# Gate product by token quarters, ranks carried in PSUM and a centred first layer, in a graph-attention layer with a routed feed-forward layer

## Chip, core and metric

One core of one Trainium2 chip. The metric is the device time of one execution in microseconds (us); the number of a kernel is the median of its runs. One execution was also recorded by the hardware profiler; all rows below are from it.

## What is computed

x holds 128 graphs of 128 nodes with 128 channels, adj an adjacency matrix for each graph. A graph-attention layer on the normalized x is added to x, then a feed-forward layer with eight experts, of which each token uses the one with the largest gate value:

```
h = feat @ W
logits = (h @ a_1).T + h @ a_2 + (h @ a_12) @ h.T
e = where(adj > 0, leaky_relu(logits, 0.2), -9e15)
h_out = feat @ W_1 + (softmax(e) @ feat) @ W_2
x = x + elu(h_out)                    # feat = layernorm(x)

H = gelu(layernorm(x) @ W1 + b1)      # 128 -> 512
probs = softmax(H @ Wg + bg)          # 8 experts
e = argmax(probs)
x = x + probs[e] * (H @ Wd[e] + bd[e])
```

## The kernel before

The program has two passes. In the **first pass** 32 groups of four graphs (512 tokens) go through a software pipeline of 39 slots. In slot t each engine works on several groups at once, `back(t, k, NG)` naming the group t - k: the layer norm and its transposes are one slot back (`d_norm`, `t_fT`), the logits two (`t_lg`), the softmax and h_out three (`t_pT`, `t_hout`), elu and the second statistics four (`d_elu`, `d_x2`), the hidden layer five (`d_norm2`, `t_xT`, `t_hid`), the gate six, and the routing seven (`d_route`, `send`). In the **second pass** 34 tiles of four times 128 rows are loaded sorted by expert, the hidden layer is computed again, and each row is multiplied with its expert's matrix and sent to its place.

The order of every engine is written by hand: the function `slot` of each engine's block lists its steps, and an engine works strictly down that list. Semaphores named in `names` tie the engines together; `after(eng, sem, g)` waits until group g has passed a step.

- The **hidden layer** (`hidden`, L536 to L538) takes three products of 128x512 for each of four chunks of 128 hidden channels: x and W1 are split in a high and a low part. Before, `t_hid` is called in two pieces, with the pair product of `t_g` (L466) and the transposes of `t_gate` (L580) between them. VectorE subtracts the mean and multiplies with the inverse deviation in four operations (L972, and L1136 in the second pass).
- The **gate** needs 8 values for each token. `t_gcol` (L567) multiplies each hidden chunk with its part of wg, the four chunks into four quarters of 32 partitions of one PSUM bank; ScalarE copies that bank to gS (L707), TensorE transposes it (L580), and VectorE adds the four quarters (L997). Then follow the maximum, the exponent's argument gd, and the one-hot choice hot (L1004 to L1020).
- **Ranks**: `t_rank` counts with fourteen small products how many earlier tokens of the group chose each expert, and the group's totals (L591 to L596). VectorE keeps the running totals in carry, adds them, picks the chosen one and turns it into a row number, desti (L1043 to L1054).
- **GpSimd** sends four blocks of 128 rows to their row numbers (L394), then computes the inverse deviations of two groups (`power`, L359 and L361) and the shift "below" of the first layer norm (L369, L371), for which the next slot's fn (L873) waits.
- **ScalarE** has exponents (L726, L735, L761) and gelu (L752) in two function tables, and a table load stands where the function changes.

After the last group VectorE works out which tile belongs to which expert (L1109 to L1127), and the second pass begins when all rows are in memory.

Of the kernel before, what the change touches and what calls it, by code (L numbers as in the profile page):

```python
# [5 lines left out]
F32 = mybir.dt.float32  # L6
# [45 lines left out]
def build(nc, x, adj, g_w, g_a1, g_a2, g_a12, g_w1, g_w2, f_w1, f_b1, f_wg, f_bg, f_wd, f_bd, rows, out):  # L52
# [11 lines left out]
    DEPTH1, DEPTH2 = 7, 4  # L64

    ctx = ExitStack()
    with ctx:
# [31 lines left out]
        carry_i = sb("carry_i", [P, NE], I32)
        carry = sb("carry", [P, NE])  # L100
        region0 = sb("region0", [P, NE])
        part_f = sb("part_f", [P, 1])
        part_i = sb("part_i", [P, 1], I32)
# [39 lines left out]
        gS = sb("gS", [P, 2, N])  # L143
        gsum = sb("gsum", [P, 2, TPG, NE])
# [9 lines left out]
        pos2 = sb("pos2", [P, 2, TPG, NE])  # L154
        dest = sb("dest", [P, 2, TPG])
# [32 lines left out]
        ps_gate = ps[:, B_TR, :].rearrange("p (t h e) -> p t e h", t=TPG, e=QUAD)[:, :, 0:NE, :]  # L188
        ps_rank = ps[:, B_SM, 128:128 + TPG * NE].rearrange("p (t e) -> p t e", e=NE)
        ps_tot = ps[:, B_SM, 192:192 + NE]  # L190

        def bank(b):
# [13 lines left out]
                 "gcol_ps", "gS_ok", "gate_ps", "gsum_ok", "gl_ok", "gmx_ok", "gd_ok", "gate_exp", "gs_ok", "prob_ok", "hit0", "hit1", "hmx_ok", "hot_ok",  # L206
                 "rank_ps", "pos_ok", "tok_ok", "tok_next", "carried", "pos_hot", "dest_ok", "desti_ok"]
# [52 lines left out]
        def _(sp):  # L260
            def load_weights(n):
# [53 lines left out]
        def _(pool):  # L315
# [13 lines left out]
            nc.gpsimd.iota(carry_i[:], pattern=[[REGION, NE]], base=0, channel_multiplier=0).then_inc(consts, 1)  # L329
            nc.gpsimd.iota(part_i[:], pattern=[[0, 1]], base=0, channel_multiplier=1).then_inc(consts, 1)  # L330
# [20 lines left out]
            pool.wait_ge(consts, 24)  # L351
# [32 lines left out]
            def send(t, tiles):  # L384
                g = back(t, 7, NG)
# [44 lines left out]
        def _(pe):  # L430
# [5 lines left out]
            pe.wait_ge(consts, 24)  # L436
# [9 lines left out]
            pe.wait_ge(setup_dve, 10)  # L446

# [47 lines left out]
            def t_pT(t):  # L495
# [4 lines left out]
                after(pe, S["gS_ok"], g, 3)  # L500
# [19 lines left out]
            def t_xT(t):  # L520
# [6 lines left out]
                after(pe, S["gsum_ok"], g, 2)  # L527
# [30 lines left out]
            def t_gcol(t):  # L558
# [6 lines left out]
                after(pe, S["gS_ok"], g, 1)  # L565
# [3 lines left out]
                m.then_inc(S["gcol_ps"], 1)  # L569

            def t_gate(t):

                g = back(t, 6, NG)
                if g is None:
                    return
                after(pe, S["gS_ok"], g)
                after(pe, S["xT_ok"], g, -1, last=NG)
                after(pe, S["xlo_ok"], g, -1, last=NG)
                for b in range(TPG):
                    m = nc.tensor.transpose(bank(B_TR)[:, b, :], gS[:, g.two, b * P:(b + 1) * P], ident[:])  # L580
                m.then_inc(S["gate_ps"], 1)

            def t_rank(t):
                g = back(t, 6, NG)
# [4 lines left out]
                after(pe, S["carried"], g, 1)  # L589
# [621 lines left out]
```

## Time and profile before

| | us |
|---|---|
| median of 3 runs (668.48 to 670.59) | 669.71 |
| the profiled execution | 669.13 |
| its span, first to last instruction | 667.4 |
| TensorE busy | 600.3 |
| VectorE busy | 503.4 |
| ScalarE busy | 439.8 |
| GpSimd busy | 387.7 |

The span holds a filling part up to about 92 us, a steady stretch of the first pass to 351 us, its emptying to about 418 us, and the second pass. GpSimd's busy time counts its own instructions and not the gaps between two transfers that it issues.

### The profile page before, as it was taken

The page shows a single profiled execution, that of the slowest core. Times are in us where ns is not written, and L with a number is a line of the kernel's source. Part 1 is how long each engine was busy: PE and PEld are TensorE (multiplying, and loading weights), DVE is VectorE, ACT ScalarE, POOL GpSimd, SP SyncE. Part 2 cuts the span into 40 slices and gives each one's busy share as a digit, 9 for nine tenths or more (in the row PEclk, how much of TensorE's full clock was granted, in tenths as well). Part 3 has the DMA queues.
Part 4 walks back from the last instruction along what each step waited for, and adds up shares of the span by engine and source line. Part 5 has one row for each costly group of instructions (what it writes and reads, how often), then busy time and mean ns, then how long its engine had stood idle before and what let it go on. Part 6 is the DMA issues. An engine that isn't in the chain of part 4 may idle for free.

```text
span 667.4 us, 16712 instructions
## 1 busy us (share of the span) xinstructions
PE 600.3 (90%) x4338; PEld 498.4 (75%) x4368; DVE 503.4 (75%) x2041; ACT 439.8 (66%) x876; POOL 387.7 (58%) x585
## 2 busy tenths in 40 slices
PE   3779999999999999999999750699999999999993
PEld 2568777777777777777777530599999899999993
DVE  4689999999999999999998735456565656656551
ACT  0469898989898989899999750444444444444350
POOL 4223766667676767576755445046656565656566
PEclk9999999999999999999999975799999999999998
DMA  5441313121212131222210002222323232232220
GB/s 131 101 153 35 90 54 93 54 90 56 89 57 89 58 88 57 85 61 83 65 53 31 24 26 79 53 62 77 82 74 84 74 85 77 78 81 75 79 60 27
DMA packets 66348, 47.88 MB, mean 72 GB/s; under 512 B 9143, under 2 KB 60855, under 8 KB 66258
## 3 DMA queue, kind: packets, MB, share of 16 engines
q1 hardware_dynamic: 56626, 29.15, 16.3%
q0 software_dynamic: 8480, 17.13, 7.9%
q8 instruction: 40, 0.66, 0.4%
q10 hardware_dynamic: 1152, 0.54, 0.3%
q14 instruction: 50, 0.41, 0.2%
HBM read 29.13 MB, written 18.17 MB: 71 GB/s over the span
## 4 chain that ended last, share of the span: by engine, by line
PE 46%; ACT 17%; DVE 17%; issue 13%; POOL 4%; DMA 1%; SPq 1%; POOLq 0%; ACTq 0%; DVEq 0%
PE ps L658 17%; ACT hT L752 8%; PE ps L536 7%; PE ps L538 6%; PE ps L537 6%; DVE fn L873 4%; ACT L761 4%; DVE pr L924 3%; ACT L752 3%; PE ps L502 3%; DVE rowb L944 3%; DVE rr L935 2%; PE ps L627 2%; POOL rows L394 2%; POOL out L421 1%
## 5 line engine op out<-in xcount | busy, mean ns | idle before, releaser
L394 POOL DMA_INDIRECT rows<-rowb,desti x128 | 129.0, 1008 | 112.1 <-DVE desti L1054 80.8
L421 POOL DMA_INDIRECT out<-xb,desti x136 | 132.8, 977 | 49.5 <-issue 49.2
L803 ACT ACTIVATE hT<-ps,b1f 128x512 f32<-128x512 f32 x136 | 88.7, 691 | 85.2 <-PE ps L538 85.2
L658 PE MATMUL ps<-wd,hT 128*128 x1088 | 126.9, 275 | 0.0
L658 PEld LDWEIGHTS ps<-wd,hT 128*128 128x128 f32 x1088 | 124.2, 192 | 0.1
L536 PE MATMUL ps<-xT_hi,w_hi 128*128 128x512 f32 x264 | 114.7, 434 | 6.8 <-ACT xT_hi L743 2.9
L537 PE MATMUL ps<-xT_hi,w_lo 128*128 128x512 f32 x264 | 105.4, 399 | 0.0
L538 PE MATMUL ps<-xT_lo,w_hi 128*128 128x512 f32 x264 | 105.3, 399 | 0.0
L1176 DVE SCALAR_TENSOR_TENSOR xb<-ps,rowb,xb 128x128 f32<-128x128 f32 x136 | 38.3, 345 | 73.4 <-PE ps L658 73.4
L752 ACT ACTIVATE hT<-ps,b1f 128x512 f32<-128x512 f32 x128 | 81.5, 695 | 0.9 <-PE ps L538 0.5
L536 PEld LDWEIGHTS ps<-xT_hi,w_hi 128*128 128x128 f32 x264 | 50.6, 192 | 22.6 <-issue 5.7
L538 PEld LDWEIGHTS ps<-xT_lo,w_hi 128*128 128x128 f32 x264 | 50.5, 191 | 12.5
L794 ACT CAST xT_hi<-ps 128x512 fp32r<-128x512 f32 x34 | 19.9, 586 | 57.5 <-PE ps L627 57.5
L537 PEld LDWEIGHTS ps<-xT_hi,w_lo 128*128 128x128 f32 x264 | 50.7, 192 | 7.8 <-issue 0.2
L752 ACT ACT_TABLE_LOAD x32 | 41.1, 1283 | 14.0 <-PE ps L538 14.0
L516 PE MATMUL ps<-f,pT 128*128 128x128 f32 x256 | 49.5, 275 | 0.0
L726 ACT ACTIVATE pr<-lg,nmax 128x128 f32<-128x128 f32 x128 | 49.4, 389 | 0.0
L515 PE MATMUL ps<-w1g,fT 128*128 128x128 f32 x256 | 49.4, 275 | 0.0
L1136 DVE TENSOR_SCALAR xn<-rowb 128x128 f32<-128x128 f32 x136 | 38.9, 351 | 7.2 <-DMA rowb<-rows 7.2
L515 PEld LDWEIGHTS ps<-w1g,fT 128*128 128x128 f32 x256 | 41.2, 191 | 3.7 <-issue 1.0
L418 POOL TENSOR_TENSOR turn<-half 1x1 f32<-1x1 f32 x34 | 7.2, 211 | 63.1 <-DVE xb L1176 63.0
L1147 DVE TENSOR_TENSOR xT_lo<-ps,xT_hi 128x512 fp32r<-128x512 f32 x34 | 23.5, 692 | 25.4 <-PE ps L627 14.8
(158 smaller groups left out, 1298.2 us busy)
## 6 DMA issues: line engine op xcount, KB each, us to landing
rowb<-rows SPq DMA_DIRECT2D x132, 66.0 KB, 1.9
xb<-x SPq DMA_DIRECT2D x32, 256.0 KB, 2.9
adjb<-adj SPq DMA_DIRECT2D x32, 256.0 KB
out<-xb,desti POOLq DMA_INDIRECT x136, 2.3
rows<-rowb,desti POOLq DMA_INDIRECT x128
bd_all<-L_ffn_bd SPq DMA_DIRECT2D x1, 512.0 KB, 5.7
rows<-padrow ACTq DMA_DIRECT2D x4, 66.0 KB, 1.7
rows<-padrow SPq DMA_DIRECT2D x4, 66.0 KB, 2.1
```

The lines of the kernel that those rows point to most:

```text
L394: nc.gpsimd.indirect_dma_start(rows[:, :], bass.IndirectOffsetOnAxis(desti[:, g.ring, b:b + 1], 0), rowb[:, g.ring, b, :], None, bounds_ch ...
L421: nc.gpsimd.indirect_dma_start(out_rows[:, :], bass.IndirectOffsetOnAxis(ctok[:, q.ring, b:b + 1], 0), cout[:, q.ring, b, :], None, bounds ...
L515: nc.tensor.matmul(bank(B_H)[:, b, :], fT[:, g.ring, b * P:(b + 1) * P], w1g[:], start=True, stop=False)
L516: m = nc.tensor.matmul(bank(B_H)[:, b, :], pT[:, g.two, b * P:(b + 1) * P], f2[:, g.ring, b, :], start=False, stop=True)
L536: nc.tensor.matmul(acc, w_hi, hi, start=True, stop=False)
L537: nc.tensor.matmul(acc, w_lo, hi, start=False, stop=False)
L538: return nc.tensor.matmul(acc, w_hi, lo, start=False, stop=True)
L658: m = nc.tensor.matmul(bank(B_Y + q.two)[:, b, :], chT[:, q.two, h, b * P:(b + 1) * P], wd[:, bass.ds(w * (NCH * C) + h * C, C)], start=(h ...
L726: nc.scalar.activation(pr[:, g.two, b, :], lg[:, g.two, b, :], ACT.Exp, bias=nmax[:, g.two, b:b + 1], accum_out=psumr[:, g.two, b:b + 1]). ...
L752: nc.scalar.activation(hT[:, g.two, h, :], ps[:, HID_BANK[h], :], ACT.Gelu, bias=b1f[:, h:h + 1]).then_inc(S["hid_ok"], 1)
L803: nc.scalar.activation(chT[:, q.two, h, :], ps[:, C_HID + h, :], ACT.Gelu, bias=b1f[:, h:h + 1]).then_inc(C_["hid"], 1)
L1136: m = V.tensor_scalar(cxn[:, q.two, b, :], crow[:, q.ring, b, 0:C], crow[:, q.ring, b, MEAN:MEAN + 1], crow[:, q.ring, b, RSTD:RSTD + 1], ...
```

## The change

- `t_gate` replaces `t_gcol`, the copy gS and the transposes. Each hidden chunk is multiplied in four products of 128 tokens; quarter q takes, of each of the four graphs, the 32 tokens from 32 q on, and the four chunks add up in PSUM. One VectorE transpose in 32x32 blocks then puts tokens on partitions.
- `t_rank` leaves the row numbers in PSUM for the whole pass. Each group first adds what the group before still owes (`onward`), then its own ranks; VectorE multiplies with hot and reduces straight to integers. A last `onward` gives the totals for the tables.
- W1 is multiplied by the centring matrix once, in slot 2 (`t_center`), after which `split_w1` reads it from PSUM. xn then needs only the inverse deviation, one operation over 512 columns, in both passes.
- One operation makes the masked choice from gd. All four chunks of `t_hid` stand in one block. ScalarE asks for gelu's table with an activation of one column (`a_table`) ahead of relu, and the gate's exponent comes after the four gelus, one slot earlier by group than before. VectorE's list is written in another order.

```diff
+            def t_center(t):
+                if t != 2:
+                    return
+                pe.wait_ge(w_loaded, 16 * 3)
+                nc.tensor.matmul(ps[:, B_HID + 1, :], center[:], w1f[:], start=True, stop=True).then_inc(setup_pe, 1)
...
-                for h in range(NCH):
-                    m = nc.tensor.matmul(ps[QUAD * h:QUAD * (h + 1), B_G, :], wg[:, h, :], hT[:, g.two, h, :],
-                                         start=True, stop=True)
...
-                for b in range(TPG):
-                    m = nc.tensor.transpose(bank(B_TR)[:, b, :], gS[:, g.two, b * P:(b + 1) * P], ident[:])
+                    tokens = hT[:, g.two, h, :].rearrange("p (t n) -> p t n", t=TPG)
+                    for q in range(P // QUAD):
+                        m = nc.tensor.matmul(ps_gate[QUAD * q:QUAD * (q + 1), :], wg[:, h, :],
+                                             tokens[:, :, QUAD * q:QUAD * (q + 1)], start=(h == 0), stop=(h == NCH - 1))
                 m.then_inc(S["gate_ps"], 1)
+            def onward(two, tiles):
+                nc.tensor.matmul(ps_rank[:, 0:tiles, :], rest[:], hot[:, two, 0:tiles, :], start=False, stop=False,
+                                 skip_group_check=True)
+                for a in range(1, TPG):
+                    n = min(tiles, TPG - a)
+                    m = nc.tensor.matmul(ps_rank[:, 0:n, :], ones_bf[:], hot[:, two, a:a + n, :], start=False, stop=True,
+                                         skip_group_check=True)
+                return m
...
             def slot(t):
-                t_gcol(t)
+                t_f2(t)
+                t_center(t)
                 t_xT(t)
-                t_f2(t)
+                t_gate(t)
                 t_lg(t)
                 t_fT(t)
                 t_pT(t)
-                t_hid(t, (0,))
-                t_hid(t, (1,))
+                t_hid(t, range(NCH))
                 t_g(t)
-                t_gate(t)
-                t_hid(t, (2, 3))
                 t_hout(t)
                 t_rank(t)
...
-                a_gate(t)
                 a_expm(t)
                 a_exp(t)
                 a_xT(t)
-                a_gS(t)
+                a_table(t)
                 a_relu(t)
+                a_pT(t)
                 a_fT(t)
-                a_pT(t)
-                a_gelu(t, (0, 1))
+                a_gelu(t, range(NCH))
+                a_gate(t)
                 a_gT(t)
-                a_gelu(t, (2, 3))
...
-                dve.wait_ge(w_loaded, 16 * 3)
-                V.tensor_copy(w1_hi[:], w1f[:]).then_inc(w1_parts, 1)
+                dve.wait_ge(setup_pe, 4)
+                V.tensor_copy(w1_hi[:], ps[:, B_HID + 1, :]).then_inc(w1_parts, 1)
...
-                for b in range(TPG):
-                    m = V.tensor_scalar(xn2[:, g.two, b, :], rowb[:, g.ring, b, 0:C], rowb[:, g.ring, b, MEAN:MEAN + 1],
-                                        rowb[:, g.ring, b, RSTD:RSTD + 1], ALU.subtract, ALU.mult)
-                m.then_inc(S["xn_ok"], 1)
+                V.tensor_tensor(xn2[:, g.two], rowb[:, g.ring, :, 0:C],
+                                rowb[:, g.ring, :, RSTD:RSTD + 1].to_broadcast([P, TPG, C]), ALU.mult).then_inc(S["xn_ok"], 1)
...
-                    V.tensor_reduce(gsum[:, g.two], ps_gate, AX.X, ALU.add).then_inc(S["gsum_ok"], 1)
+                    V.transpose(glT[:, g.two].rearrange("p t e -> p (t e)"), ps_gate).then_inc(S["glT_ok"], 1)
```

Three places show what moves. TensorE at the head of a slot, first before, then after; xn is the input of the hidden layer, hT its output, f2 the product for the attention sum:

```order
L567 MATMUL ps<-hT,wg 32x512 x4
L529 MATMUL ps<-ident,xn 128x128 x4
L477 MATMUL ps<-w2g,fT 128x128 x4
L489 MATMUL ps<-maskb,far 128x512
L491 MATMUL ps<-fT,gT 128x128 x4
```

```order
L480 MATMUL ps<-w2g,fT 128x128 x4
L531 MATMUL ps<-ident,xn 128x128 x4
L571 MATMUL ps<-hT,wg 32x128 x16
L492 MATMUL ps<-maskb,far 128x512
L494 MATMUL ps<-fT,gT 128x128 x4
```

The gate product moved from the first place to the third, behind f2 and the transposes of xn, and has sixteen parts.

ScalarE through one slot, first before, then after; ge is the gate's exponent, ex and pr are the exponents of elu and softmax, scrap is the one-column activation:

```order
L761 ACT_TABLE_LOAD
L761 ACTIVATE ge<-gd 128x32
L735 ACTIVATE ex<-ps 128x512
L726 ACTIVATE pr,psumr<-lg,nmax 128x128 x4
L743 CAST xT_hi<-ps 128x512
L707 COPY gS<-ps 128x512
L715 ACTIVATE relu<-ps 128x512
L683 COPY fT<-ps 128x512
L699 COPY pT<-ps 128x512
L752 ACT_TABLE_LOAD
L752 ACTIVATE hT<-ps,b1f 128x512 x2
L691 COPY gT<-ps 128x512
```

```order
L764 ACT_TABLE_LOAD
L764 ACTIVATE ge<-gd 128x32
L697 COPY gT<-ps 128x512
L733 ACTIVATE ex<-ps 128x512
L724 ACTIVATE pr,psumr<-lg,nmax 128x128 x4
L741 CAST xT_hi<-ps 128x512
L756 ACT_TABLE_LOAD
L756 ACTIVATE scrap<-b1f 128x1
L713 ACTIVATE relu<-ps 128x512
L705 COPY pT<-ps 128x512
L689 COPY fT<-ps 128x512
L750 ACTIVATE hT<-ps,b1f 128x512 x4
```

The table load for gelu stands ahead of relu, gS is gone, gT follows the gate's exponent, and the four gelus stand together.

VectorE around the layer norms and the routing, first before, then after; rr and rowb are the two steps of elu:

```order
L972 TENSOR_SCALAR xn<-rowb 128x128 x4
L1043 TENSOR_TENSOR pos<-ps,carry 128x32
L1030 TENSOR_REDUCE gs<-ge 128x4
L1047 TENSOR_TENSOR carry<-ps,carry 128x8
L1048 TENSOR_TENSOR pos<-pos,hot 128x32
L873 TENSOR_SCALAR fn<-xb,below,rstd 128x128 x4
L1051 TENSOR_REDUCE dest<-pos 128x4
L1033 RECIPROCAL rowb<-gs 128x4
L935 SCALAR_TENSOR_TENSOR rr<-ps,xb 128x512
L1054 CAST desti<-dest 128x4
L944 SCALAR_TENSOR_TENSOR rowb<-ex,rr 128x4x128
```

```order
L973 TENSOR_TENSOR xn<-rowb 128x512
L1040 TENSOR_TENSOR pos<-ps,hot 128x32
L937 SCALAR_TENSOR_TENSOR rr<-ps,xb 128x512
L875 TENSOR_SCALAR fn<-xb,below,rstd 128x128 x4
L1044 TENSOR_REDUCE desti<-pos 128x4
L919 RECIPROCAL rsum<-psumr 128x4
L996 STREAM_TRANSPOSE glT<-ps 128x128
L983 TENSOR_TENSOR xT_lo<-ps,xT_hi 128x512
L926 TENSOR_TENSOR pr<-pr,rsum 128x512
L885 COPY f<-ps 128x512
```

The row numbers desti come right behind fn, rr moved ahead of fn, and the new transpose stands ahead of xT_lo and pr.

## Rows read from the trace of the kernel before

**Rows 1.** Busy time by stretch: stretch, us, then each engine's busy us, granted clock, DMA.

```profile
core 0: us, PE busy (x) PEld busy (x) DVE busy (x) ACT busy (x) POOL busy (x), PEclk, DMA share, GB/s
92.53:351.37 258.84, 254.43 (x1934) 199.99 (x1956) 251.16 (x1105) 237.84 (x507) 172.73 (x277) 1.00 0.23 70
435.32:639.32 204.00, 204.00 (x1440) 186.38 (x1439) 121.90 (x420) 92.62 (x150) 122.81 (x150) 1.00 0.29 78
```

**Rows 2.** Timeline, TensorE, one slot: start, us, engine, line, operation, tiles, count.

```profile
299.99 1.07 PE L567 MATMUL ps<-hT,wg 128*32 128x512 f32 x8
300.99 0.66 PE L529 MATMUL ps<-ident,xn 128*128 128x128 f32 x4
301.48 1.06 PE L477 MATMUL ps<-w2g,fT 128*128 128x128 f32 x8
302.59 1.05 PE L491 MATMUL ps<-fT,gT 128*128 128x128 f32 x8
303.48 0.60 PE L456 MATMUL ps<-ident,fn 128*128 128x128 f32 x4
304.22 0.65 PE L502 MATMUL ps<-ident,pr 128*128 128x128 f32 x4
304.87 0.47 PE L536 MATMUL ps<-xT_hi,w_hi 128*128 128x512 f32 x1
...
306.35 1.02 PE L466 MATMUL ps<-fT,pair 128*128 128x512 f32 x2
307.20 0.60 PE L580 MATMUL ps<-ident,gS 128*128 128x128 f32 x4
307.56 0.48 PE L536 MATMUL ps<-xT_hi,w_hi 128*128 128x512 f32 x1
...
309.04 0.38 PE L515 MATMUL ps<-w1g,fT 128*128 128x128 f32 x2
...
310.83 0.19 PE L591 MATMUL ps<-hot,before 128*128 128x8 bf16 x2
```

**Rows 3.** Timeline, the same slot, VectorE and GpSimd: from fn to the next fn.

```profile
300.69 1.11 DVE L873 TENSOR_SCALAR fn<-xb,below,rstd 128x128 f32<-128x128 f32 x4
...
302.48 0.15 DVE L1054 CAST desti<-dest 128x4 int32<-128x4 f32 x1
...
303.44 1.10 POOL L394 DMA_INDIRECT rows<-rowb,desti  x1 [2.37 <-DVE desti L1054]
...
311.56 0.20 POOL L371 TENSOR_TENSOR below<-mv,std 128x4 f32<-128x4 f32 x1
311.70 0.18 POOL L380 CAST rowb<-tok 128x4 int32<-128x4 f32 x1
...
311.95 1.11 DVE L873 TENSOR_SCALAR fn<-xb,below,rstd 128x128 f32<-128x128 f32 x4
```

**Rows 4.** Timeline, the same slot: operations whose durations are used.

```profile
303.48 0.69 DVE L924 TENSOR_TENSOR pr<-pr,rsum 128x512 f32<-128x512 f32 x1
...
305.89 1.28 ACT L752 ACT_TABLE_LOAD   x1 [0.39 <-PE ps L538]
...
307.84 0.29 DVE L997 TENSOR_REDUCE gsum<-ps 128x32 f32<-128x128 f32 x1
...
310.31 1.11 DVE L972 TENSOR_SCALAR xn<-rowb 128x128 f32<-128x128 f32 x4
```

**Rows 5.** Timeline, slot 2 of the filling part, VectorE and TensorE.

```profile
22.50 0.69 DVE L883 COPY f<-ps 128x512 f32<-128x512 f32 x1 [3.48 <-PE ps L477]
...
23.69 0.60 PE L456 MATMUL ps<-ident,fn 128*128 128x128 f32 x4
```

**Rows 6.** Timeline, the end of the first pass, GpSimd and VectorE.

```profile
400.08 1.07 POOL L394 DMA_INDIRECT rows<-rowb,desti  x1 [4.80 <-DVE desti L1054]
...
404.66 1.28 DVE L1118 TENSOR_TENSOR past<-tile_no,incl 1x1088 f32<-1x1088 f32 x1
...
404.99 0.99 POOL L380 CAST rowb<-tok 128x4 int32<-128x4 f32 x1
```

More of the change, by code:

```diff
@@ L98, in build @@
         first = sb("first", [P, NE])
[L99 to L103, printed above, removed]
+        region_i = sb("region_i", [P, TPG, NE], I32)
+        region0 = sb("region0", [P, TPG, NE])
+        scrap = sb("scrap", [P, 1])
         upto = sb("upto", [P, NE, NE])
@@ L699, in a_pT @@
                 nc.scalar.copy(pT[:, g.two], ps[:, B_G, :]).then_inc(S["pT_ok"], 1)
-            def a_gS(t):
-                g = back(t, 6, NG)
-                if g is None:
-                    return
-                after(act, S["gcol_ps"], g)
-                after(act, S["gate_ps"], g, 2)
-                nc.scalar.copy(gS[:, g.two], ps[:, B_G, :]).then_inc(S["gS_ok"], 1)
             def a_relu(t):
@@ L748, in a_gelu @@
                     return
-                after(act, S["gcol_ps"], g, 2)
+                after(act, S["gate_ps"], g, 2)
                 for h in chunks:
@@ L753, in a_gelu, with a_table @@
                                          bias=b1f[:, h:h + 1]).then_inc(S["hid_ok"], 1)
+            def a_table(t):
+                if back(t, 5, NG) is not None:
+                    nc.scalar.activation(scrap[:], b1f[:, 0:1], ACT.Gelu)
             def a_gate(t):
-                g = back(t, 7, NG)
+                g = back(t, GATE_EXP, NG)
                 if g is None:
@@ L1041, in d_route @@
                     after(dve, S["rank_ps"], g)
-                    after(dve, S["carried"], g, 1)
-                    V.tensor_tensor(pos[:, g.two], ps_rank, carry[:].unsqueeze(1).to_broadcast([P, TPG, NE]),
-                                    ALU.add).then_inc(S["pos_ok"], 1)
+                    V.tensor_tensor(pos[:, g.two], ps_rank, hot[:, g.two], ALU.mult).then_inc(S["pos_ok"], 1)
                 if k == 1:
                     after(dve, S["pos_ok"], g)
-                    V.tensor_tensor(carry[:], ps_tot, carry[:], ALU.add).then_inc(S["carried"], 1)
-                    V.tensor_tensor(pos2[:, g.two], pos[:, g.two], hot[:, g.two], ALU.mult).then_inc(S["pos_hot"], 1)
-                if k == 2:
-                    after(dve, S["pos_hot"], g)
-                    V.tensor_reduce(dest[:, g.two], pos2[:, g.two], AX.X, ALU.add).then_inc(S["dest_ok"], 1)
-                if k == 3:
-                    after(dve, S["dest_ok"], g)
-                    V.tensor_copy(desti[:, g.ring], dest[:, g.two]).then_inc(S["desti_ok"], 1)
+                    with nc.allow_low_precision(reason="row numbers: whole numbers below 2**24"):
+                        V.tensor_reduce(desti[:, g.ring], pos[:, g.two], AX.X, ALU.add).then_inc(S["desti_ok"], 1)
             def slot(t):
@@ L1093, in slot @@
                 d_gate(t, 3)
+                if not filling:
+                    d_stats(t)
+                d_stats2(t)
+                d_aggr2(t)
+                d_leaky(t)
                 d_gate(t, 4)
+                if not filling:
+                    d_aggr(t)
                 d_gate(t, 5)
+                d_max(t)
                 d_gate(t, 6)
+                d_prob(t, 0)
+                d_prob(t, 1)
             slots(slot, NG, DEPTH1)
@@ L1134, in c_norm @@
                 after(dve, C_["xT_ps"], q, 2)
-                for b in range(TPG):
-                    m = V.tensor_scalar(cxn[:, q.two, b, :], crow[:, q.ring, b, 0:C], crow[:, q.ring, b, MEAN:MEAN + 1],
-                                        crow[:, q.ring, b, RSTD:RSTD + 1], ALU.subtract, ALU.mult)
-                m.then_inc(C_["xn"], 1)
+                V.tensor_tensor(cxn[:, q.two], crow[:, q.ring, :, 0:C],
+                                crow[:, q.ring, :, RSTD:RSTD + 1].to_broadcast([P, TPG, C]), ALU.mult).then_inc(C_["xn"], 1)
             def c_lo(t):
```

127 lines of the change are left out of this document (53 added, 74 removed).

## Prediction

> **What bounds the kernel now.** I read the busy table by stretch first [rows 1]. The program has two passes. In the first, 23 slots from 92.53 to 351.37 us take 258.84 us, 11.25 us each; TensorE is busy for 254.43 of them, VectorE for 251.16, ScalarE for 237.84. TensorE's granted clock is 1.00 there, the 2.4 GHz level. In the second pass (435 to 639 us) TensorE is busy all the time and VectorE for 121.90 of 204.00. So the second pass is TensorE alone, and the first is three engines that are all nearly full, where what counts is the ring of waits that returns to itself once a slot.
>
> Then I followed one slot on TensorE, start to start [rows 2]: gate product 1.00 (299.99 to 300.99), transposes of xn 0.49, the f2 products with the mask product behind them 1.11 (I split it 0.89 and 0.22, the four f32 128x128 products that follow taking 0.89), logits 0.89, transposes of fn 0.5, of pr 0.5, six products of the first layer 1.48, the pair product 0.85, transposes of gS 0.36, the other six 1.48, h_out 1.79, and for the ranks what is left of the slot, 0.42. The transposes of pr and the first layer start 0.24 and 0.15 later than that packing allows. Everything but these 0.39 is work, so a shorter slot needs less work on TensorE.
>
> Third, GpSimd, which the busy table calls two thirds busy: its line is a ring too [rows 3]. fn starts at 300.69 on VectorE; four of them take 1.03, but the row numbers (desti) are converted only at 302.48, ready at 302.63. The first row transfer starts 0.81 later, at 303.44, and from there to the end of "below" at 311.76 takes 8.32 with no wait between. The next fn starts at 311.95. That adds up to 1.94 + 0.81 + 8.32 + 0.19 = 11.26: this ring is as long as the slot, although GpSimd idles while it waits for desti.
>
> **The change part by part, for one slot of the first pass.** Gate product: four products of 512 columns become sixteen of 128, four for each of the four hidden chunks, on four column quarters; the columns streamed per quarter are the same, 4 x 128 = 512. The old four took 1.00 in all, while one 512-column product on the full array takes 0.85 [rows 2], so quarters now run side by side. If they still do, the new block costs 1.00, plus a little for four starts: I take 1.05. If not one ran beside another, it would be 16 x 0.22 (the spacing of the f32 128x128 products, 0.89 for four) = 3.5. I stay near the lower end, since its row is the same kind of product on the same quarters. What goes with it: the transposes of gS (0.36 on TensorE), the copy gS of 128x512 on ScalarE (L707) and the reduction of 0.29 (L997) [rows 4]. In place of the last stands a VectorE transpose of 128x128 from PSUM, which no row shows. Its nearest rows are that reduction, which reads the same columns (0.29), and a full pass over 512 columns (0.69, L924) [rows 4]; I take 0.30, and each 0.1 more is 0.1 a slot. The Trainium skill (VectorE: DVE Perf Modes, section The three transpose paths) gives 311 ns for a bf16 128x128 transpose on VectorE; by it the sum would be the same.
>
> Ranks: fourteen small products (0.42) become eight, 0.25; the carry and its additions leave VectorE, six route operations become two. Centred first layer: xn needs one multiplication of 128x512 instead of four of 128x128, 0.69 for 1.11 [rows 4]. VectorE had 10.92 busy a slot (251.16 / 23); I count some 1.2 us less, 9.7. ScalarE had 10.34 (237.84 / 23); gS goes (a 128x512 pass, about half a us), a one-column activation comes (about 0.2), so some 10.0. The number of table loads stays at two a slot, 1.28 each; the one for the hidden layer stood behind a wait for its product [rows 4] and is now asked for ahead of relu, where ScalarE's other work does not depend on it.
>
> TensorE alone: 11.26 - 0.36 - 0.17 + 0.05 - 0.39 of waits = 10.4. But two rings decide, and I lay both.
> - GpSimd's ring: desti now follows the fn operations directly and is one reduction (0.18): 1.03 + 0.18 + 0.81 + 8.32 + 0.17 = 10.5.
> - The gate ring: first layer 2.95 in one block, pair 0.85, h_out 1.79, ranks 0.25, f2 0.89, xn transposes 0.49, gate product 1.05 = 8.27; its result 0.1 later; on VectorE the transpose 0.30, then xT_lo and pr, which stand behind it in VectorE's order, 0.69 each; 0.05 to TensorE; the transposes of pr 0.5; the next first layer: 10.6.
>
> So the slot becomes about 10.6 (10.57 unrounded), 0.68 less, and 23 x 0.68 = 15.6 us in the steady stretch.
>
> The beginning: W1 is now centred by a TensorE product in slot 2, and VectorE's queue stands still until it is there, with fn, f2 and the mask behind. That product follows f2, whose result VectorE took at 22.50 [rows 5]. I add one product (1.0), two passes over 512 columns out of PSUM (0.69 each) and fn (1.1): fn is ready near 26.0, its transposes, at 23.69 before [rows 5], come some 2.2 later. A cost of 2.2; bounds 0, if the filling slots absorb it, and 4. The filling slots up to 92.53 get part of the steady gain: 3.0, an estimate, bounds 0 and 4. The emptying: the last transfers are GpSimd's, which start at 400.08 [rows 6] after the last hidden blocks, each without its 0.36 and 1.28 in the way, and three slots at half the steady gain: 2.5, bounds 0 and 5. The final count takes one more round trip to TensorE, hidden under transfers: GpSimd still sends when the tables are done. Second pass: only the first xn is on the path, 0.4; the others lie under TensorE.
>
> Sum: 15.6 - 2.2 + 3.0 + 2.5 + 0.4 = 19.3 us off the span of 667.4, so 648.1; the profiled execution took 669.13, 1.73 more than its span, which gives 649.8, and the median lies 0.58 above it: **650 us**.
>
> **Rivals.**
> - Column quarters run one after another (slower). Sixteen products with accumulation might wait for each other. At 3.5 the gate ring grows by 2.45, the slot to 13.0, 1.77 above now: 23 x 1.77 = 41, less the other gains: about 705 us. It decides from a block of 1.75 on: there the slot is 11.25 again and nothing is won. For it: no row shows accumulation on a quarter; against it: the old block. Chance 0.10; a block halfway, within 0.3% of now, 0.03.
> - GpSimd's ring is stretched. xn becomes an operation with two inputs from SBUF and runs 0.69 at a stretch just when GpSimd works out rstd, std and below. At the end of pass 1 one such VectorE operation holds 404.66 to 405.94, and a GpSimd conversion under it takes 0.99 (in the steady stretch it takes 0.18) [rows 3, 6]. A hold of 0.2 to 0.6 in each slot makes the ring 10.7 to 11.1: 653 to 662 us. The Trainium skill (SBUF — State Buffer, section SBUF: two separate sides) calls the port pair that the two engines share an exclusive lock; by that rule the cost would be up to the operation's length. The trace agrees for that conversion. Against it: pr, which also reads two SBUF tiles, runs from 303.48 beside GpSimd's stretch, which shows no wait [rows 3, 4]. Chance 0.15.
> - ScalarE's ring. The row maxima's exponent and the copy gT now stand behind all four hidden activations and a table load, and VectorE ends its slot on that exponent, with xn, h and fn queued behind. If ScalarE is 0.3 later than I laid it, the slot is 10.9: 658 us. Chance 0.12.
> - The waits shrink to TensorE's own 10.4 and the filling gains fully: 643 us. Chance 0.12.
>
> **How the numbers follow.** My forecast (slot 10.5 to 10.7) has 0.48, and it is the likeliest single case: 650. The range 641 to 664 takes in the two stretched rings and the better case, and leaves out the serial quarters, the halfway block and what is worse than my prices, together about 0.2. A measurement of this kernel can tell about 0.3% from no change, 2 us. Faster: 0.48 + 0.15 + 0.12 + 0.12 = 0.87; within: 0.03; slower: 0.10.
>
> **What would show it.** The distance of the pair product's starts: 10.6, not 11.25. The gate block: sixteen products within 1.0 to 1.2, their starts in fours. The VectorE transpose: 0.3. The last row transfer of a slot: GpSimd's wait for desti should shrink from 2.37 to about 1.7 [rows 3]. ScalarE: no wait ahead of a table load for the hidden layer. fn's second transposes: near 26 instead of 23.69. Second pass: TensorE full, same length. I am wrong if the block is over 1.75, if GpSimd's conversions or std are stretched in every slot, or if a wait for the gate's exponent shows on VectorE.

## Result, and the profile after

The changed kernel takes **664.49 us** (median of four runs, 663.41 to 666.09) against 670.15 for the kernel before on the same chip: ratio 0.9918, interval 0.9894 to 0.9943. It is faster, by 0.8% where some 3% were forecast, and lies outside the range. The profiled execution has a span of 663.2 against 667.4. Of all runs behind this document one, of b3 below, took 711.10 at a mean granted clock of 0.84 where the others had 0.97, and is left out.

The starts of the pair product divide the 4.2 us. Before, slots 9 to 32 start at 92.53 to 351.37; now at 96.16 to 350.38. So the 23 steady slots give 258.84 - 254.22 = 4.6 (11.05 each, not 11.25), the filling loses 3.6, and what follows gives 3.2.

The busy table by stretch (first and second pass) answers to [rows 1]:

```profile
core 0: us, PE busy (x) PEld busy (x) DVE busy (x) ACT busy (x) POOL busy (x), PEclk, DMA share, GB/s
96.16:350.38 254.22, 234.26 (x2255) 199.78 (x2277) 229.74 (x945) 228.90 (x507) 186.70 (x277) 1.00 0.24 72
435.00:639.00 204.00, 204.00 (x1446) 186.93 (x1445) 110.44 (x331) 92.02 (x150) 132.91 (x151) 1.00 0.29 79
```

Every engine that was nearly full has room now; only GpSimd got busier, 172.73 to 186.70. The work went away as planned and the slot hardly moved: something that is not busy time sets it. The chain that ended last (by engine, by line) names GpSimd, with 26%:

```profile
PE 39%; POOL 26%; issue 20%; DVE 8%; ACT 3%; DMA 2%; POOLq 1%; SPq 1%; DVEq 0%; ACTq 0%
PE ps L664 17%; POOL rows L390 12%; PE ps L538 5%; POOL rstd L357 5%; PE ps L540 5%; PE ps L539 5%; DVE fn L875 4%; POOL rowb L357 4%; PE ps L633 2%; POOL ve L355 2%; POOL out L417 1%; ACT hT L750 1%; PE ps L469 1%; POOL below L367 1%; POOL std L365 1%
```

The same line by engine for the kernel before, where GpSimd had 4%:

```profile
PE 46%; ACT 17%; DVE 17%; issue 13%; POOL 4%; DMA 1%; SPq 1%; POOLq 0%; ACTq 0%; DVEq 0%
```

One slot of GpSimd's ring, fn to fn, in the timeline of VectorE and then GpSimd; it answers to [rows 3]:

```profile
300.10 1.11 DVE L875 TENSOR_SCALAR fn<-xb,below,rstd 128x128 f32<-128x128 f32 x4 [0.71 <-POOL below L367]
301.13 0.18 DVE L1044 TENSOR_REDUCE desti<-pos 128x4 int32<-128x32 f32 x1
...
302.10 0.74 DVE L926 TENSOR_TENSOR pr<-pr,rsum 128x512 f32<-128x512 f32 x1
...
303.46 0.68 DVE L946 SCALAR_TENSOR_TENSOR rowb<-ex,rr 128x512 f32<-128x512 f32 x1
...
308.96 0.69 DVE L973 TENSOR_TENSOR xn<-rowb 128x512 f32<-128x512 f32 x1
...
302.12 1.11 POOL L390 DMA_INDIRECT rows<-rowb,desti  x1 [1.59 <-DVE desti L1044]
303.53 1.46 POOL L390 DMA_INDIRECT rows<-rowb,desti  x1 [0.30 <-issue]
305.30 0.97 POOL L390 DMA_INDIRECT rows<-rowb,desti  x1 [0.31 <-issue]
306.57 0.97 POOL L390 DMA_INDIRECT rows<-rowb,desti  x1 [0.30 <-issue]
307.55 0.25 POOL L355 TENSOR_SCALAR ve<-rowb 128x4 f32<-128x4 f32 x1
307.89 1.04 POOL L357 TENSOR_TENSOR rowb<-ve,half 128x4 f32<-128x4 f32 x1
308.93 0.22 POOL L355 TENSOR_SCALAR ve<-mv 128x4 f32<-128x4 f32 x1
309.23 1.33 POOL L357 TENSOR_TENSOR rstd<-ve,half 128x4 f32<-128x4 f32 x1
310.63 0.20 POOL L365 TENSOR_TENSOR std<-ve,rstd 128x4 f32<-128x4 f32 x1
310.91 0.20 POOL L367 TENSOR_TENSOR below<-mv,std 128x4 f32<-128x4 f32 x1
```

fn now waits 0.71 for "below", which it did not before. The ring is 1.03 (fn to desti) + 0.18 + 0.81 + 8.99 (302.12 to 311.11) + 0.03 = 11.04: the slot. Two lines are longer than their like. The second transfer takes 1.46 beside 0.97 for the third; x2 (L946, two SBUF inputs) starts just ahead of it. The power for rstd takes 1.33 beside 1.04 for the one before; xn (L973, two SBUF inputs) lies over its start. In 21 of the 24 steady slots the second transfer is the long one; in the other three it is the first (1.63 or 1.64, the second 0.97), of which more below. TensorE pays: its transposes of pr wait 0.69 in this slot.

```profile
302.89 0.66 PE L505 MATMUL ps<-ident,pr 128*128 128x128 f32 x4 [0.69 <-DVE pr L926]
...
310.52 1.08 PE L571 MATMUL ps<-hT,wg 128*32 128x128 f32 x32
```

The second line is the new gate block, 1.08 for what took 1.07 [rows 2]: the quarters run side by side.

The filling, VectorE's and TensorE's timelines, answers to [rows 5]:

```profile
23.95 0.69 DVE L842 CAST w_hi<-ps 128x512 fp32r<-128x512 f32 x1 [6.90 <-PE ps L449]
...
42.11 0.87 DVE L856 BATCH_NORM_STATS2 bn<-xb 128x6 f32<-128x128 f32 x4 [0.52 <-DMA xb<-x]
42.90 0.85 DVE L955 BATCH_NORM_STATS2 bn<-rowb 128x6 f32<-128x128 f32 x4
...
47.82 1.11 DVE L875 TENSOR_SCALAR fn<-xb,below,rstd 128x128 f32<-128x128 f32 x4 [0.89 <-POOL below L367]
...
22.35 1.56 PE L449 MATMUL ps<-w1f,center 128*128 128x512 f32 x2
...
26.44 0.66 PE L459 MATMUL ps<-ident,fn 128*128 128x128 f32 x4 [1.43 <-DVE fn L875]
```

VectorE stands 6.90 until the centring product is done (before, it stood 3.48 for f2 [rows 5]), and fn's transposes come at 26.44 (23.69 before). In slot 4 the statistics of x wait for a load of x, with those of x2 behind.

### The profile page after: what moved, and what is told of

The parts are those of the page before. It is cut to its first block, busy times and chain, and to the rows that moved or that the text cites. A ratio compares the mean times of both kernels' runs of the same rounds, so it can differ in the third digit from the quotient of the medians.

```text
span 663.2 us, 17073 instructions
## 1 busy us (share of the span) xinstructions
PE 574.2 (87%) x4790; PEld 499.3 (75%) x4820; DVE 459.2 (69%) x1715; ACT 427.9 (65%) x876; POOL 412.6 (62%) x584
## 4 chain that ended last, share of the span: by engine, by line
PE 39%; POOL 26%; issue 20%; DVE 8%; ACT 3%; DMA 2%; POOLq 1%; SPq 1%; DVEq 0%; ACTq 0%
PE ps L664 17%; POOL rows L390 12%; PE ps L538 5%; POOL rstd L357 5%; PE ps L540 5%; PE ps L539 5%; DVE fn L875 4%; POOL rowb L357 4%; PE ps L633 2%; POOL ve L355 2%; POOL out L417 1%; ACT hT L750 1%; PE ps L469 1%; POOL below L367 1%; POOL std L365 1%
## 5 line engine op out<-in xcount | busy, mean ns | idle before, releaser
L390 POOL DMA_INDIRECT rows<-rowb,desti x128 | 142.5, 1113 | 88.1 <-DVE desti L1044 56.3
L538 PE MATMUL ps<-xT_hi,w_hi 128*128 128x512 f32 x264 | 111.2, 421 | 5.2 <-issue 2.1
L414 POOL TENSOR_TENSOR turn<-half 1x1 f32<-1x1 f32 x34 | 16.4, 482 | 62.0 <-DVE xb L1161 61.9
L1147 DVE SCALAR_TENSOR_TENSOR xb<-bd_all,rowb 128x128 f32<-128x128 f32 x136 | 38.9, 347 | 17.8 <-issue 17.8
L875 DVE TENSOR_SCALAR fn<-xb,below,rstd 128x128 f32<-128x128 f32 x128 | 35.6, 342 | 19.2 <-POOL below L367 19.2
L357 POOL TENSOR_TENSOR rstd<-ve,half 128x4 f32<-128x4 f32 x32 | 41.0, 1282 | 2.7
```

The lines of the kernel that those rows point to most:

```text
L357: nc.gpsimd.tensor_tensor(out_of(g), ve_[:, g.two], half[:], ALU.pow).then_inc(S[done], 1)
L390: nc.gpsimd.indirect_dma_start(rows[:, :], bass.IndirectOffsetOnAxis(desti[:, g.ring, b:b + 1], 0), rowb[:, g.ring, b, :], None, bounds_ch ...
L538: nc.tensor.matmul(acc, w_hi, hi, start=True, stop=False)
L875: m = V.tensor_scalar(fn[:, g.two, b, :], xb[:, g.ring, b, :], below[:, g.two, b:b + 1], rstd[:, g.two, b:b + 1], ALU.subtract, ALU.mult)
```

## Experiments

The slot is the mean of 23 steady slots. Ratios are to the kernel before; the changed kernel has 11.05, 664.49 and 0.9918.

| run | slot, us | median, us | ratio, 95% interval |
|---|---|---|---|
| e2 desti ahead of fn | 10.31 | 646.69 | 0.9649 (0.9627 to 0.9671) |
| e1 xn in four | 10.86 | 660.02 | 0.9854 (0.9831 to 0.9877) |
| e5 x2 ahead of the transfers | 10.76 | 660.16 | 0.9854 (0.9829 to 0.9878) |
| e3 W1 later | 11.07 | 662.74 | 0.9906 (0.9873 to 0.9939) |
| e4 statistics of x2 first | 11.06 | 665.53 | 0.9938 (0.9916 to 0.9959) |
| c1 = e2 + e3 + e4 | 10.31 | 643.86 | 0.9611 (0.9591 to 0.9632) |
| b1 before, x2 later | 11.87 | 687.04 | 1.0263 (1.0237 to 1.0290) |
| b2 before, desti ahead of fn | 11.28 | 670.40 | 1.0009 (0.9993 to 1.0024) |
| b3 before, centred W1 | 11.26 | 671.49 | 1.0005 (0.9987 to 1.0023) |
| b4 = b2 + b3 | 11.29 | 672.89 | 1.0043 (1.0028 to 1.0058) |
| b5 = b2, pr ahead of x2 | 11.28 | 672.52 | 1.0037 (1.0020 to 1.0054) |
| b6 = b4, x2 behind xT_lo | 10.73 | 656.65 | 0.9794 (0.9776 to 0.9811) |

**e2: is GpSimd's ring the bound?**

```diff
+                d_route(t, 1)
                 d_norm(t)
-                d_route(t, 1)
```

> The changed kernel with one VectorE instruction moved: the reduction that makes the row numbers (desti) stands ahead of the four fn operations, not behind them. Theory (GpSimd's ring sets the slot: fn 1.03, desti 0.18, 0.81 to the first transfer, 8.99 of transfers, powers, std and below, and back to fn): desti is then ready while GpSimd still works, fn leaves the ring on that side, fn's wait of 0.71 for below goes, and the slot falls from 11.05 to the next ring, which I had laid at 10.57: 10.5 to 10.7, so 23 x 0.35 to 0.55 = 8 to 13 us less, about 651 to 656. Rival (the slot is set by the gate's way through TensorE, ScalarE and VectorE, and GpSimd only follows): pair starts stay 11.0 to 11.1 apart, 663 to 665. Second rival (GpSimd's transfers, now earlier, meet other VectorE operations and are stretched by them): a gain under 0.2 a slot, 660 or more.

The slot fell to 10.31, the time to 646.69. TensorE, VectorE and GpSimd in the timeline, then the busy table:

```profile
307.94 0.66 PE L505 MATMUL ps<-ident,pr 128*128 128x128 f32 x4
...
307.22 0.67 DVE L926 TENSOR_TENSOR pr<-pr,rsum 128x512 f32<-128x512 f32 x1
...
303.10 1.04 POOL L357 TENSOR_TENSOR rstd<-ve,half 128x4 f32<-128x4 f32 x1
...
306.07 1.20 POOL L390 DMA_INDIRECT rows<-rowb,desti  x1 [0.92 <-DVE desti L1044]
307.57 1.17 POOL L390 DMA_INDIRECT rows<-rowb,desti  x1 [0.30 <-issue]
...
94.77:331.81 237.04, 237.04 (x2278) 199.70 (x2277) 228.36 (x945) 228.95 (x507) 175.04 (x277) 1.00 0.25 77
```

No wait ahead of the transposes of pr; TensorE is busy for all of 237.04, at its higher level (clock 1.00). GpSimd waits 0.92 for desti and is no bound. Its stretches became smaller too, some 0.3 in a slot where x2 and xn cost 0.78, since every step came to lie elsewhere beside VectorE. That alone would leave the ring near 10.6 (my estimate: 11.04 less 0.47), so the slot of 10.31 needs the other effect as well: with desti moved, the transfers no longer wait for fn. So the ring was the bound. Both rivals fell, and so did my gate ring of 10.57: no ring is longer than 10.31 here.

**e1: does xn's form stretch the power?**

```diff
-                V.tensor_tensor(xn2[:, g.two], rowb[:, g.ring, :, 0:C],
...
+                for b in range(TPG):
+                    m = V.tensor_scalar(xn2[:, g.two, b, :], rowb[:, g.ring, b, 0:C], rowb[:, g.ring, b, RSTD:RSTD + 1],
+                                        None, ALU.mult)
+                m.then_inc(S["xn_ok"], 1)
```

> The changed kernel with xn made by four multiplications of 128x128 by a per-row scalar instead of one multiplication of two SBUF inputs over 128x512. VectorE pays 1.11 for 0.69, but has a wait of 0.71 ahead of fn. Theory A (an operation with two SBUF inputs stretches GpSimd's power for rstd, 1.33 against 1.04): rstd falls to 1.05 to 1.1 and the slot from 11.05 to about 10.8, 658 to 660. Theory B (any VectorE operation that reads and writes only SBUF does it; in the kernel before, four xn operations lay over a power of 1.18): rstd 1.18 to 1.35, slot 10.9 to 11.1, 660 to 665. Rival (GpSimd's ring does not set the slot): 0 to 0.4 a slot slower, 664 to 673.

Its timeline, GpSimd and then VectorE:

```profile
305.03 1.12 POOL L357 TENSOR_TENSOR rstd<-ve,half 128x4 f32<-128x4 f32 x1
...
304.77 0.88 DVE L974 TENSOR_SCALAR xn<-rowb 128x128 f32<-128x128 f32 x4
```

rstd fell by 0.21, the slot by 0.19 to 10.86: a VectorE operation that costs 0.19 more made the kernel faster. The time lies by theory A, the power just short of its 1.05 to 1.1; the four-operation form still adds 0.08 to the power's 1.04. But the edit changes two things, the second input and the length of one operation, so it does not show which of them counts.

**b1: x2 put over a transfer in the kernel before.**

```diff
-                d_x2(t)
                 d_probs(t)
                 d_probs_n(t)
+                d_x2(t)
```

> The kernel before with x2, a VectorE operation with two SBUF inputs, moved behind pr, so that it starts some 0.7 after the first row transfer of GpSimd instead of ahead of it. Theory (such an operation stretches a transfer by about 0.5, as in the changed kernel, where the transfer under x2 takes 1.46 and the others 0.97, and GpSimd's ring bounds the kernel before too): the first transfer takes about 1.6 instead of 1.11, the slot 11.7 to 11.8 instead of 11.25, 23 x 0.5 = 11.5 us more, about 681. Rival (the kernel before is bounded by TensorE, busy 254.43 of 258.84 us there, and GpSimd has a wait of 2.37 in each slot to give): a longer transfer shows, the slot stays 11.25 and the time 669 to 671. Third (the 1.46 comes from something other than x2): transfers stay 1.11 and 0.97, time unchanged.

Its timeline, GpSimd and then VectorE:

```profile
304.21 1.58 POOL L394 DMA_INDIRECT rows<-rowb,desti  x1 [2.33 <-DVE desti L1054]
...
304.12 0.68 DVE L944 SCALAR_TENSOR_TENSOR rowb<-ex,rr 128x512 f32<-128x512 f32 x1
```

The first transfer took 1.58 for 1.10 [rows 3], as the theory had it; the slot grew by 0.61, 0.1 more than that, and the time by 17.7 (669.34 for the kernel before on that chip), more than the 11.5 expected. One more step became longer: ve (L359), which now meets maskb (the mask's conversion on VectorE, L902), took 0.60 on average for 0.25. The cost of x2 over a transfer, 0.47 to 0.49, is the same in two kernels.

**e5: x2 taken off the transfer.**

```diff
                 d_route(t, 1)
+                d_x2(t)
                 d_probs(t)
...
-                d_x2(t)
```

> The changed kernel with x2 moved forward on VectorE, to directly behind fn and desti, so that it runs in GpSimd's 0.81 ahead of the first row transfer, as in the kernel before, instead of over the second. desti stays behind fn. Theory (fn and desti in GpSimd's ring, and x2 and xn stretching GpSimd under them): the second transfer falls from 1.46 to 0.97, rstd stays 1.33 under xn, the ring is 11.05 - 0.49 = 10.56, and TensorE waits a little for pr, which now comes 0.6 later after fn: slot 10.55 to 10.8, 653 to 659. Rival 1 (the delayed pr sets the slot): 11.0 or more, 664 and up. Rival 2 (the second transfer is long for another reason): 1.46 again, slot 11.05.

Its timeline, TensorE, VectorE and GpSimd:

```profile
309.38 0.65 PE L505 MATMUL ps<-ident,pr 128*128 128x128 f32 x4 [0.41 <-DVE pr L926]
...
304.35 0.19 DVE L1028 TENSOR_REDUCE gs<-ge 128x4 f32<-128x32 f32 x1 [0.61 <-ACT ge L764]
...
306.07 1.11 DVE L875 TENSOR_SCALAR fn<-xb,below,rstd 128x128 f32<-128x128 f32 x4
...
303.95 1.04 POOL L357 TENSOR_TENSOR rstd<-ve,half 128x4 f32<-128x4 f32 x1
...
309.49 0.97 POOL L390 DMA_INDIRECT rows<-rowb,desti  x1 [0.30 <-issue]
```

The second transfer is 0.97 again. rstd is 1.04 too, which I had not expected: xn starts 0.71 behind its start and costs std 0.13 instead (0.33 for 0.20). fn waits for nothing on GpSimd; TensorE waits 0.41 for pr, as in rival 1, and VectorE 0.61 for the gate's exponent. By the order of the instructions the slot of 10.76 is now a ring from VectorE's gs to the end of pr (4.98) and from there over TensorE's transposes and ScalarE's queue, with its gelus and table load, back to the exponent and gs (5.77). The slot is in the range given, the time, 660.16, one above it.

**e3 and e4: the filling.** e3 moves the centring; e4 exchanges two calls.

```diff
-                t_center(t)
...
                 t_g(t)
+                t_center(t)
...
-                    if t == 2:
-                        split_w1()
...
                 d_prob(t, 1)
+                if t == 3:
+                    split_w1()
```

> The changed kernel with the centring of W1 moved out of VectorE's way: its TensorE product stands behind the pair product of slot 2 instead of behind f2, and VectorE takes it apart at the end of slot 3 instead of ahead of fn in slot 2. Theory (the filling is one chain and the 2.77 that slot 2 lost stay lost): the pair starts from slot 2 on come 2 to 2.8 earlier, 661 to 662. Rival (the filling absorbs it, because slot 4 waits for the load of x and later slots for GpSimd): the pair start of slot 8 is within 0.5 of 96.16 - that of the changed kernel - and the time 664 to 665.

```diff
+                d_stats2(t)
+                d_aggr2(t)
                 if not filling:
                     d_stats(t)
-                d_stats2(t)
-                d_aggr2(t)
```

> The changed kernel with one pair of lines exchanged on VectorE: the statistics of x2 ahead of those of x. In slot 4 the statistics of x wait for a load of x that begins only when rr has been made (3.84 us), and those of x2 stand behind them, with GpSimd's powers and fn behind. Theory (that order costs the filling its second loss, 11.60 from slot 4 to slot 5 against 9.89 before): slot 4 to 5 falls to 9.9 to 10.5, steady slots stay 11.05, 662.5 to 663.5. Rival (the load itself is what slot 5 waits for): 11.4 to 11.6 again, 664 to 665. The steady slot tells nothing of the theory unless it moves: then GpSimd's powers came to lie over other VectorE operations.

In e3 the pair product of slot 2 starts at 25.69 (27.78 in the changed kernel), that of slot 9, which the expectation calls slot 8, at 93.57 (96.16): nothing of it is absorbed. The span is 2.6 shorter; the medians differ by less, 1.75, and the two sets of runs overlap. e4 alone gained nothing (665.53 where 662.5 to 663.5 was expected). Its profile cannot weigh the exchange, since the granted clock dropped in that stretch (its busy table, 33 to 48 us):

```profile
33.00:48.00 15.00, 12.41 (x63) 9.92 (x64) 9.13 (x31) 5.56 (x16) 2.93 (x6) 0.77 0.42 139
```

0.77 is a mean: in part of the stretch TensorE was at its 1.2 GHz level, where the changed kernel shows 1.00.

**c1: e2, e3 and e4 together.**

> The changed kernel with three moves: desti ahead of fn (e2), the centring of W1 later (e3), and the statistics of x2 ahead of those of x in VectorE's order (e4). If the three gains add (e2: pair starts 10.31 apart; e3: 2.6 less by slot 8; e4: 1 to 1.8 less at slot 4): 646.7 - 2.6 - 1.5 = about 642 to 643. Rival (TensorE, which has no wait left in e2's steady slots, takes back in later slots what the filling gains): 645 to 647.

643.86, 2.8 below e2, and the two sets of runs do not overlap. Slot 4 to 5 takes 10.22, against 11.00 in e3 and 11.60 in the changed kernel. Since the first desti is made in slot 7, 0.8 of this is the exchange, which so pays beside the late centring (one profile of each). Its last pair product stands 4.0 ahead of e2's, but what follows takes 1.1 longer; why is not traced. It is the fastest version found: 3.9% under the kernel before, 3.1% under the changed one.

**b2 to b6: what set 11.25 before.** My reading of the kernel before took GpSimd's ring as a bound, since it is as long as the slot; against that stood the 4% that GpSimd has of the chain. b2 takes desti out of it; b3 takes 0.42 from VectorE; b4 does both.

```diff
-                d_norm(t)
                 d_route(t, 2)
                 d_prob(t, 1)
                 d_elu(t)
                 d_route(t, 3)
+                d_norm(t)
```

> The kernel before with its row numbers made ahead of fn: the two reductions of the route, 1/gs and rr stand ahead of fn, nothing else is moved. Theory A (as my forecast read it: GpSimd's ring is as long as the slot and sets it together with TensorE): desti leaves the ring, the slot falls from 11.25 towards TensorE's own work of 10.86, 23 x 0.2 to 0.35 = 5 to 8 us less, 661 to 664. Theory B (VectorE, busy 10.92 a slot and without a gap ahead of fn, is the bound of the kernel before, GpSimd just keeps up): 11.15 to 11.25, 667 to 670. Theory C (fn, 0.85 later, is late for TensorE): slower, 672 to 680.

```diff
                 t_hid(t, (2, 3))
+                t_center(t)
...
-                for b in range(TPG):
-                    m = V.tensor_scalar(xn2[:, g.two, b, :], rowb[:, g.ring, b, 0:C], rowb[:, g.ring, b, MEAN:MEAN + 1],
...
+                V.tensor_tensor(xn2[:, g.two], rowb[:, g.ring, :, 0:C],
...
-                    if t == 2:
+                    if t == 3:
                         split_w1()
```

> The kernel before with one part of the change alone: W1 is centred by a TensorE product (in the late place, slots 2 and 3), and xn of the first pass is one multiplication of 128x512 instead of four operations of 128x128. VectorE has 0.42 less a slot. Theory (two things end together at 11.25 in the kernel before: VectorE's queue, which has no gap, and GpSimd's ring of 11.26, with desti behind fn): GpSimd's ring still holds, and rstd may take 1.2 to 1.35 under the new xn: slot 11.2 to 11.5, 668 to 676. Rival (VectorE alone set the slot): 10.85 to 10.95, TensorE's own, 660 to 663.

> The same with the row numbers made ahead of fn, as in the kernel before with desti ahead alone, which had a slot of 11.28. Theory (both bounds have to go together): the slot falls to 10.85 to 10.95, TensorE's own work in the old form, 23 x 0.3 to 0.4 = 7 to 9 us less than before, 661 to 663, although neither edit alone gains. Rival (VectorE alone set the slot): the same time as with the centring alone. Rival 2 (GpSimd's first transfer, 1.79 in the run with desti ahead, keeps the ring long): 11.1 to 11.3, 667 to 671.

None gained; b4's theory fell. In b3 VectorE has a wait of 0.30 in a slot of the same 11.26, so neither VectorE's queue nor GpSimd's ring is the only bound. That wait, here from b3's timeline, shows a third ring, over the ranks:

```profile
301.93 0.19 DVE L1049 TENSOR_TENSOR pos<-ps,carry 128x32 f32<-128x32 f32 x1 [0.30 <-PE ps L603]
```

b5 tried to shorten it at pr.

```diff
-                d_norm(t)
...
-                d_x2(t)
+                d_norm(t)
                 d_probs(t)
                 d_probs_n(t)
+                d_x2(t)
                 d_xlo(t)
```

> The kernel before with two moves on VectorE that were run apart: the row numbers ahead of fn (alone: slot 11.28, no gain) and pr ahead of x2 (alone: slot 11.84, the first transfer stretched to 1.58). Theory (what sets 11.25 in the kernel before is a ring through TensorE and VectorE: ranks end, pos, fn, rr, x2, pr, then TensorE from the transposes of pr through the first layer, pair, gS and h_out to the next ranks, 4.13 + 7.12 in the run with the centred first layer; GpSimd's ring is only equally long): with both, the ring is 0.6 shorter and GpSimd is not in the way, since desti no longer waits for fn: 10.85 to 11.05, 23 x 0.2 to 0.4 = 5 to 9 us less than before, 661 to 665. Rival A (VectorE's queue itself, 10.92 busy and some 0.3 of pauses between its instructions): 11.2 to 11.3, 668 to 671. Rival B (the stretched first transfer lengthens GpSimd's ring all the same): 11.5 or more, 676 and up.

No gain either, and its timeline, TensorE and then VectorE, says why:

```profile
304.79 0.47 PE L536 MATMUL ps<-xT_hi,w_hi 128*128 128x512 f32 x1 [0.38 <-issue]
...
300.00 0.18 DVE L1043 TENSOR_TENSOR pos<-ps,carry 128x32 f32<-128x32 f32 x1
...
304.00 0.68 DVE L983 TENSOR_TENSOR xT_lo<-ps,xT_hi 128x512 fp32r<-128x512 f32 x1
...
311.28 0.19 DVE L1043 TENSOR_TENSOR pos<-ps,carry 128x32 f32<-128x32 f32 x1
```

The first layer (304.79) stands for xT_lo, ready at 304.68, with x2 still ahead of it: the trace names no releaser for its 0.38, but the kernel waits for xT_lo there, and it is the last to come. From pos to the first layer 4.79, from there over the ranks to the next pos 6.49: 11.28. b6 takes x2 out of that ring as well; its edit, shown against b4:

```diff
                 d_norm(t)
-                d_x2(t)
                 d_probs(t)
                 d_probs_n(t)
                 d_xlo(t)
+                d_x2(t)
```

> The kernel before with three moves together: xn of one multiplication with a centred first layer (alone: slot 11.25), the row numbers ahead of fn (alone: 11.28; both: 11.29), and x2 behind xT_lo. Theory (three things end together at 11.25 in the kernel before: VectorE's queue, GpSimd's ring with desti behind fn, and a ring that runs from the ranks over VectorE's pos, rr, fn, x2, pr and xT_lo to TensorE's first layer, which waited 0.38 for xT_lo in the run with pr ahead of x2, and back to the ranks; each edit takes one of them, so only all three gain): x2's 0.6 leaves the last ring, TensorE's own 10.83 to 10.86 is left, slot 10.85 to 11.0, 23 x 0.25 to 0.4 = 6 to 9 us less, 660 to 664. Rival (something else, ScalarE with its two table loads above all, sets 11.25): 11.2 to 11.3, 668 to 673.

Its busy table:

```profile
92.00:336.00 244.00, 244.00 (x1941) 197.49 (x1940) 238.58 (x1028) 233.15 (x503) 177.04 (x275) 1.00 0.24 74
```

TensorE is full and the slot 10.73, better than expected, with the old gate product and the old ranks. Without x2's move (b4) the slot stays 11.29, so the ring over xT_lo is a real bound of that kernel. b4's long first transfer (1.79) does not explain it, since in b5 that takes 1.19 in the same slot. x2's move was tried neither alone nor with only one of the two others, so how much VectorE's queue and GpSimd's ring hold by themselves stays open.

## Why the prediction was wrong

**The step that failed** is GpSimd's ring after the change: "1.03 + 0.18 + 0.81 + 8.32 + 0.17 = 10.5", with 8.32 taken over unchanged. It measured 8.99, since x2 adds 0.49 to the second transfer and xn 0.29 to the power for rstd, 0.11 of which the other steps give back; the last term shrank by 0.14. The ring became 11.04 and took back 0.48 of the 0.68 a slot, 11 us of 15.6. The span missed by 15.1 (663.2 for 648.1): 11.0 is this ring, 4.4 the filling, and 0.3 came back behind them. I had priced xn as a rival (10.7 to 11.1, chance 0.15) but never followed x2, which the same edit moves on VectorE from GpSimd's pause onto a transfer. That rival gave the right slot, in part by luck: xn's 0.29 alone makes its ring 10.8, and x2, which it does not name, the rest. Its time missed by 2.5 because of the filling. The signs I had set for it, conversions or std stretched in every slot, do not show (0.18 to 0.25); it was the power ahead of them.

On that rival the Trainium skill (SBUF — State Buffer, section SBUF: two separate sides) has the port pair as an exclusive lock, also for VectorE operations with two SBUF inputs beside GpSimd instructions that read SBUF, and whichever starts first gets it. The runs agree that x2 and xn hold GpSimd up (e1, b1, e5), and, for the transfers, that the order of the starts decides. My counter-argument, pr beside the first transfer, misread this: in those rows the transfer started 0.04 ahead of pr (303.44 and 303.48 [rows 3, 4]). In the changed kernel pr starts 0.02 to 0.04 ahead of the transfer, and in 3 of 24 steady slots the transfer is the one that loses. One of them, VectorE and then GpSimd:

```profile
268.91 0.67 DVE L926 TENSOR_TENSOR pr<-pr,rsum 128x512 f32<-128x512 f32 x1
...
268.95 1.63 POOL L390 DMA_INDIRECT rows<-rowb,desti  x1 [1.60 <-DVE desti L1044]
270.88 0.97 POOL L390 DMA_INDIRECT rows<-rowb,desti  x1 [0.30 <-issue]
```

In the other 21 slots pr takes 0.74 or 0.75 in place of 0.67, and the transfer 1.10 or 1.11. So pr is no harmless operation.

**The filling** failed by its sign: -2.2 + 3.0 forecast, -3.6 measured. The centring was priced nearly right (2.75 at fn's transposes for 2.2), and none of it was absorbed. The gain of 3.0 assumed the steady gain in slots that are not yet steady. Those became longer, slot 4 to 5 by 1.7: 0.6 of that goes with the early centring (e3), 0.8 more with the order of the statistics (c1), and the rest is not traced. Only the slots from 6 to 9 gained, 2.1 together.

**The reading of before** was incomplete. By their lengths three things ended together near 11.25: VectorE's queue, GpSimd's ring (with 0.19 left ahead of fn, 0.03 in the changed kernel) and the ring from the ranks over xT_lo. I named TensorE with its waits of 0.39, and GpSimd's ring. That the third ring explains the waits is argued from b5 and b6; that each of the others would alone have held 11.25 is not shown. The change opens the third ring, by putting x2 behind xT_lo, and with the same move loads GpSimd's.

**The gate ring**, 10.57 (its terms as written add up to 10.60), was too long by at least 0.26. I added whole durations on VectorE, 0.30 + 0.69 + 0.69; in e2 the starts of the transpose, xT_lo and pr stand 0.24 and 0.58 apart, as neighbours overlap by some 0.1: that is 0.19 of it.

**What held:** the gate block (1.08 for 1.05), the VectorE transpose (0.28 for 0.30, an f32 block from PSUM; for the bf16 case the Trainium skill, VectorE: DVE Perf Modes, section The three transpose paths, has 311 ns), TensorE's own slot (10.31 in e2 for 10.4), no wait ahead of the hidden layer's table load, and emptying with the second pass (3.2 for 2.9: 2.7 up to the second pass's first xT_hi, for 2.5, and 0.5 for 0.4). The column quarters ran side by side, and the rival of a late gate exponent shows only as 0.27 on VectorE, ahead of a wait for GpSimd that hid it; with GpSimd's ring shorter (e5) it is 0.61 and part of the ring that sets the slot.

## What to carry to other kernels

When a change shortens full engines, write down every ring of waits with its length and ask which comes next; a ring that runs over an engine two thirds busy can be the one, and rings that tie hide each other, so that single edits (b2, b3) show nothing. For each operation that moves on one engine, look up what the other engine does at its new place, and which of the two starts first: here one reorder freed one ring and stretched another. The cheapest repair was to take a small step that nobody needs late (desti) off the ring.

## What the hardware showed unexpectedly

x2, pr and xn are VectorE operations of 0.67 to 0.69 with two SBUF inputs. What GpSimd's instruction loses by one that is running when it starts can be worked out from the rows: nearly what is left of the VectorE operation at that moment. Losses are against 1.11 for a first transfer, 0.97 for a later one, 1.04 for a power of 128x4 and 0.20 for std.

| run | running | GpSimd's instruction | left at its start, us | loss, us |
|---|---|---|---|---|
| changed, 3 of 24 slots | pr | first transfer | 0.63 | 0.52 |
| changed | x2 | second transfer | 0.61 | 0.49 |
| b1 | x2 | first transfer | 0.59 | 0.47 |
| changed | xn | power for rstd | 0.42 | 0.29 |
| e2 | pr | second transfer | 0.32 | 0.20 |
| e5 | xn | std | 0.27 | 0.13 |

The loss is 0.11 to 0.14 less than what was left. Not every operation does this: f, a copy from PSUM, has 0.52 left at the start of the second transfer in the kernel before (304.69 and 304.85), which takes 0.97. An operation that starts just behind a transfer's start costs nothing: pr, 0.04 behind, in the kernel before (1.10), and x2, 0.04 behind, in b6, VectorE and then GpSimd:

```profile
272.30 0.68 DVE L952 SCALAR_TENSOR_TENSOR rowb<-ex,rr 128x512 f32<-128x512 f32 x1
...
272.26 0.97 POOL L394 DMA_INDIRECT rows<-rowb,desti  x1 [0.30 <-issue]
```

Two SBUF inputs are not needed for a loss. In b6 maskb, with one, starts 0.01 ahead of the ve for rstd, which takes 0.53 instead of 0.22 to 0.26; and in b1 ve took up to 0.79 with maskb starting 0.1 behind it, so the order of starts does not settle every case. In b2, where fn ends over the start of the first transfer and x2 follows on directly (0.80 left in all, 0.68 lost), the transfer took 1.79:

```profile
303.42 1.79 POOL L394 DMA_INDIRECT rows<-rowb,desti  x1 [1.89 <-DVE desti L1054]
```
